# Scores five tiles ahead, value products in halves, and two clearings moved from VectorE to GpSimd

**Profiler page.** How to read it: one execution, slowest core, us unless ns; L and a number is a source line. 1 busy time by engine, 2 the same in 40 slices (tenths; PEclk the granted TensorE clock), 3 DMA queues, 4 the chain that set the end, 5 groups by cost and what they waited for, 6 DMA issues and landing times.

```text
span 2455.5 us, 46321 instructions
## 1 busy us (share of the span) xinstructions
PE 1961.0 (80%) x11286; PEld 1226.7 (50%) x11286; DVE 2286.7 (93%) x8657; ACT 1778.6 (72%) x3593; POOL 1940.0 (79%) x3140
## 2 busy tenths in 40 slices
PE   3775857788888888888888888888888888888877
PEld 1232335555555555555555555555555555555555
DVE  5664879999999999999999999999999999999996
ACT  2343657777787878777777777777877787778775
POOL 5731657888888888888888788888888888888885
PEclk9887979999999999999999999999999999999999
DMA  1000100000000000000000000000000000000000
GB/s 36 15 6 22 31 5 3 3 12 3 13 2 13 2 13 2 13 2 11 2 13 2 2 13 2 13 2 13 2 13 2 13 2 13 0 13 2 12 3 14
DMA packets 30736, 22.07 MB, mean 9 GB/s; under 512 B 14229, under 2 KB 27291, under 8 KB 30683
## 3 DMA queue, kind: packets, MB, share of 16 engines
q1 hardware_dynamic: 26996, 18.72, 2.9%
q0 software_dynamic: 2048, 2.10, 0.4%
q10 hardware_dynamic: 1639, 0.65, 0.1%
HBM read 15.03 MB, written 2.10 MB: 7 GB/s over the span
## 4 chain that ended last, share of the span: by engine, by line
DVE 56%; PE 12%; issue 7%; POOL 6%; ACT 4%; DVEq 1%; POOLq 0%; SPq 0%; DMA 0%; ACTq 0%
DVE c_largest L1716 15%; DVE c_left L1714 14%; DVE c_left_lesser L1706 6%; DVE c_greater L1704 5%; DVE c_greater L1677 5%; DVE c_greater L1708 5%; DVE c_largest L1718 5%; PE c_ps_o L1138 4%; PE c_ps_s L1119 3%; PE c_ps_t L1126 2%; ACT c_scores L1359 1%; POOL c_lesser L1539 1%; ACT c_expT L1374 1%; PE c_ps_f L1168 1%; POOL c_masked L1638 1%
## 5 line engine op out<-in xcount | busy, mean ns | idle before, releaser
L1138 PE MATMUL c_ps_o<-c_expT,room 128*33 128x128 f32 x5120 | 656.6, 275 | 338.7 <-ACT c_expT L1374 336.6
L1138 PEld LDWEIGHTS c_ps_o<-c_expT,room 128*33 128x33 f32 x5120 | 519.1, 111 | 583.0 <-ACT c_expT L1374 559.3
L1638 POOL TENSOR_TENSOR c_masked<-c_scores,c_masked 128x516 f32<-128x516 f32 x512 | 655.6, 1280 | 27.5 <-ACT c_masked L1364 22.9
L1364 ACT ACTIVATE c_masked<-c_scores,c_shift 128x516 f32<-128x516 f32 x512 | 371.8, 726 | 284.3 <-POOL c_shift L1631 282.8
L1119 PE MATMUL c_ps_s<-c_kT,room 128*128 128x512 f32 x1024 | 547.5, 617 | 1.4 <-ACT c_scores L1359 1.4
L1714 DVE MATCH_REPLACE8 c_left<-c_largest,c_left 128x274 f32<-128x274 f32 x1024 | 435.5, 425 | 0.0
L1716 DVE MAX8 c_largest<-c_left 128x8 f32<-128x274 f32 x1024 | 434.7, 425 | 0.0
L1539 POOL TENSOR_TENSOR c_lesser<-c_both,c_greater 128x258 int32<-128x258 int32 x512 | 375.3, 733 | 59.7 <-DVE c_greater L1677 0.4
L1369 ACT ACTIVATE c_masked<-c_masked,c_shift 128x516 f32<-128x516 f32 x512 | 370.5, 724 | 46.2 <-POOL c_masked L1638 45.3
L1374 ACT ACTIVATE c_expT<-c_ps_t 128x640 f32<-128x640 f32 x512 | 357.1, 698 | 26.6 <-PE c_ps_t L1128 25.9
L1359 ACT ACTIVATE c_scores<-c_ps_s 128x512 f32<-128x512 f32 x512 | 301.1, 588 | 100.3 <-PE c_ps_s L1119 96.3
(11 more groups left out here) (238 smaller groups left out, 2685.2 us busy)
## 6 DMA issues: line engine op xcount, KB each, us to landing
c_w_routed<-in_w_routed SPq DMA_DIRECT2D x64, 129.0 KB, 2.0
c_x_in<-normedT SPq DMA_DIRECT2D x32, 130.0 KB
e_w<-in_w_experts SPq DMA_DIRECT2D x32, 97.0 KB, 1.9
room<-mem_v SPq DMA_DIRECT2D x128, 0.5 KB
out<-c_result SPq DMA_DIRECT2D x15, 128.0 KB, 2.0
hidden<-in_table,token_ids POOLq DMA_INDIRECT x64, 2.5
beta<-in_betas ACTq DMA_DIRECT2D x1, 256.0 KB
gamma<-in_gammas SPq DMA_DIRECT2D x1, 256.0 KB
```

The costliest lines, as they stand in the source:

```text
L1138: last = nc.tensor.matmul(ps_o[0:HV, j * P:(j + 1) * P], vals[u][:, c, :], expT[j % 2][:, c, :], start=(c == 0), stop=(c == T))
L1364: nc.scalar.activation(masked[j % 2][:, :], scores[u][:, j, :], ACT.Relu, scale=-STEEP, bias=shift[:, j, 1:2]).then_inc(dropped, 1)
L1638: nc.gpsimd.tensor_tensor(masked[j % 2][:, :], scores[u][:, j, :], masked[j % 2][:, :], ALU.subtract) \
```

**Old kernel.**

- time, median of 3 runs: 2459.93 us (2459.33 to 2460.76)
- the profiled execution's own time, its span: 2457.3 us, 2455.5 us
- busy: VectorE, TensorE, GpSimd, ScalarE: 2286.7, 1961.0, 1940.0, 1778.6 us
- chain that ended last, by engine: VectorE 56%, TensorE 12%, issue 7%, GpSimd 6%, ScalarE 4%
- embedding gathers, issue to landing: 2.5 us, median of 64
- granted TensorE clock, mean: 0.97

**Reference program.**

```python
h = _L0_tok_ref(x, L0_tok_W)
h = h + _L0_attn_ref(_layernorm(h), L0_attn_Wq, ...)
h = h + _L0_ffn_ref(_layernorm(h), L0_ffn_Wr, ...)          # experts
h = h + _L1_attn_ref(_layernorm(h), L1_attn_w_qkv, ...)
h = h + _L1_ffn_ref(_layernorm(h), L1_ffn_route_id, ...)

def _L1_attn_ref(x, w_qkv, b_qkv, w_proj, b_proj, scale, mem_k, mem_v):
    qkv = (x @ w_qkv + b_qkv).reshape(b, n, 3, h, hd).transpose(2, 0, 3, 1, 4)
    q, k, v = (qkv[0], qkv[1], qkv[2])
    k = jnp.concatenate([k, jnp.broadcast_to(mem_k, (b, h, m, hd))], axis=2)   # 512 + 4 keys
    v = jnp.concatenate([v, jnp.broadcast_to(mem_v, (b, h, m, hd))], axis=2)
    scores = jnp.einsum('bhnd,bhsd->bhns', q, k) * hd ** (-0.5) * scale
    scores = jnp.where(diag, neg, scores)
    vk = jax.lax.top_k(scores, 32)[0][..., -1:]
    scores = jnp.where(scores < vk, neg, scores)
    attn = jax.nn.softmax(scores, axis=-1)
    out = jnp.einsum('bhns,bhsd->bhnd', attn, v)
    return out.transpose(0, 2, 1, 3).reshape(b, n, h * hd) @ w_proj + b_proj
```

**Modification.** Three things are done. The two memsets of the rows under the features go from VectorE in the setup phase to GpSimd at the start of the experts phase, and TensorE waits for them before its first expert product. In the second attention, TensorE makes one score tile in each step, tile 0 of a head in the last step of the head but one before it; the value products for two heads are made as tiles 0 and 1 behind a transpose and tiles 2 and 3 in the next step, instead of all four together. GpSimd scales the first four heads' outputs in steps 19, 23, 25 and 27 instead of 19, 21, 22 and 23.

```diff
@@ -133,7 +133,7 @@
         sem = lambda name: take(nc.alloc_semaphore(name))
         loaded, cleared, made = sem("loaded"), sem("cleared"), sem("made")
         ids_loaded, gathered = sem("ids_loaded"), sem("gathered")
-        mixed, scaled, copied, ones_set = sem("mixed"), sem("scaled"), sem("copied"), sem("ones_set")
+        mixed, scaled, copied = sem("mixed"), sem("scaled"), sem("copied")
         block = ctx.enter_context(nc.Block())
         loads = [
             (wq[:, :], a["L0_attn_Wq"]),
@@ -190,7 +190,7 @@
         def _(pe):
             pe.wait_ge(loaded, 16 * len(loads))
             nc.tensor.matmul(ps_mix[:, :], wq[:, :], wk[:, :], start=True, stop=True).then_inc(mixed, 1)
-            pe.wait_ge(scaled, 5)
+            pe.wait_ge(scaled, 4)
             for head in range(H):
                 last = nc.tensor.matmul(ps_mem[:, head, :], w_qT[:, head, :], mem_kT[:, head, :], start=True, stop=True)
             last.then_inc(mixed, 1)
@@ -210,15 +210,11 @@
         def _(dve):
             nc.vector.memset(t["mix_qk"][0:D, D:P], 0.0)
             nc.vector.memset(t["mix_qk"][D:P, 0:D], 0.0)
-            nc.vector.memset(t["normedT"][D:P, :], 0.0).then_inc(scaled, 1)
-            dve.wait_ge(scaled, 1)
-            nc.vector.memset(t["normedT"][D:D + 1, :], 1.0).then_inc(ones_set, 1)
-            dve.wait_ge(ones_set, 1)
             dve.wait_ge(loaded, 16 * len(loads))
 
             nc.vector.tensor_scalar(q_scale[:, :], q_scale[:, :], HD ** -0.5, None, ALU.mult).then_inc(scaled, 1)
             nc.vector.tensor_scalar(mem_scale[:, :], mem_scale[:, :], HD ** -0.5, None, ALU.mult).then_inc(scaled, 1)
-            dve.wait_ge(scaled, 3)
+            dve.wait_ge(scaled, 2)
             wq_part = t["w_q"][:, :].rearrange("p (h c) -> p h c", h=H)
             nc.vector.tensor_tensor(wq_part, wq_part, spread(q_scale[:, :], HD), ALU.mult).then_inc(scaled, 1)
             nc.vector.tensor_tensor(mem_kT[:, :, :], mem_kT[:, :, :], spread(mem_scale[:, :], M), ALU.mult) \
@@ -227,7 +223,7 @@
             for l in range(2):
                 nc.vector.tensor_tensor(t["w_shared"][:, l, 0:HID], t["w_shared"][:, l, 0:HID], t["ident"][:, :],
                                         ALU.add).then_inc(scaled, 1)
-            dve.wait_ge(scaled, 7)
+            dve.wait_ge(scaled, 6)
 
 
 def attention0(nc, a, t):
@@ -637,7 +633,7 @@
         shift_ready = sem("shift_ready")
         yT_ps, yT_sb = sem("yT_ps"), sem("yT_sb")
         x3_ready, x3T_ps, x3T_saved = sem("x3_ready"), sem("x3T_ps"), sem("x3T_saved")
-        vals_cleared = sem("vals_cleared")
+        vals_cleared, below_set = sem("vals_cleared"), sem("below_set")
         chain = sem("chain")
         gate = {e: sem(f"gate_{e}") for e in ("pool", "act", "dve", "pe")}
         block = ctx.enter_context(nc.Block())
@@ -707,6 +703,7 @@
             pe.wait_ge(gate_in, 16)
             nc.tensor.matmul(ps_gates, t["ones_row"][:, :], gate_row[:, :], start=True, stop=True).then_inc(gates_ps, 1)
             pe.wait_ge(ready, 1)
+            pe.wait_ge(below_set, 2)
             pe.sem_inc(y_ps, 2)
             for v in range(2):
                 products(v, v, 1)
@@ -913,6 +910,10 @@
                     nc.gpsimd.tensor_tensor(shift[:, tiles], neg_mean[:, tiles], rstd[1][:, tiles], ALU.mult) \
                         .then_inc(shift_ready, 1)
 
+            nc.gpsimd.memset(t["normedT"][D:P, :], 0.0).then_inc(below_set, 1)
+            pool.wait_ge(below_set, 1)
+            nc.gpsimd.memset(t["normedT"][D:D + 1, :], 1.0).then_inc(below_set, 1)
+            pool.wait_ge(below_set, 2)
             pool.sem_inc(h_saved, 1)
             with pool.Fori(0, PAIRS) as n:
                 hidden = t["hidden"][:, bass.ds(n * TILES, TILES), :]
@@ -1099,16 +1100,17 @@
                 nc.tensor.matmul(ps_f[:, :], t["w_q"][:, four], x, start=True, stop=True).then_inc(q_ps, 1)
                 nc.tensor.matmul(ps_s[1][:, :], t["w_k"][:, four], x, start=True, stop=True).then_inc(k_ps, 1)
 
-            def project_values(b, hh, first=False):
+            def project_values(b, hh, tiles=range(T), first=False):
 
                 x = t["normedT"][0:D + 1, 0:S] if first else x_in[hh // 4]
                 if not first:
                     pe.wait_ge(staged[hh // 4], b * 16 + 16)
                 two = t["w_vm"][:, hh:hh + 2, :].rearrange("p h c -> p (h c)")
-                for j in range(T):
+                for j in tiles:
                     last = nc.tensor.matmul(ps_v[:, OW + j * 2 * VM:OW + (j + 1) * 2 * VM],
                                             x[:, j * P:(j + 1) * P], two, start=True, stop=True)
-                last.then_inc(values_ps, 1)
+                if T - 1 in tiles:
+                    last.then_inc(values_ps, 1)
 
             def score(b, hh, j):
 
@@ -1276,19 +1278,14 @@
                 n, u, turns = b * H + hh, hh % 2, b * (H // 2) + hh // 2 + 1
                 first_batch, first = first, first and hh == 0
                 last_batch = last
-                ahead = not (last and hh >= H - 2)
+                two_more = not (last and hh >= H - 2)
                 last = last and hh == H - 1
-                if not last:
-                    score(b, hh + 1, 0)
-                if not first:
-                    apply(n - 1, 1 - u, T - 1)
-                if not last:
-                    score(b, hh + 1, 1)
-                turn_over(n, 0)
-                side(b, hh * T, first_batch, last_batch)
-                for j in range(1, T):
-                    if not last and j + 1 < T:
+                for j in range(T):
+
+                    if j + 1 < T and not last:
                         score(b, hh + 1, j + 1)
+                    elif j + 1 == T and two_more:
+                        score(b, hh + 2, 0)
                     if j == 1:
                         pe.wait_ge(v_copied, n + 1)
                         if not last:
@@ -1297,11 +1294,16 @@
                             queries_first(n - 1).then_inc(v_ps, 1)
                         else:
                             pe.sem_inc(v_ps, 1)
-                    if ahead and u == 0 and j + 1 == T:
+                    if j == 3 and u == 0 and two_more:
+                        project_values(b + (hh + 2) // H, (hh + 2) % H, (2, 3))
+                    if j:
+                        apply(n, u, j - 1, turns)
+                    elif not first:
+                        apply(n - 1, 1 - u, T - 1)
+                    turn_over(n, j)
+                    if j == 2 and u == 0 and two_more:
                         pe.wait_ge(v_copied, n + 2)
-                        project_values(b + (hh + 2) // H, (hh + 2) % H)
-                    apply(n, u, j - 1, turns)
-                    turn_over(n, j)
+                        project_values(b + (hh + 2) // H, (hh + 2) % H, (0, 1))
                     side(b, hh * T + j, first_batch, last_batch)
 
             pe.sem_inc(pv_done, O_CREDIT)
@@ -1310,6 +1312,7 @@
             pe.sem_inc(v_ps, 1)
             for j in range(T):
                 score(0, 0, j)
+            score(0, 1, 0)
             pe.wait_ge(made, 2)
             for hh in range(H):
                 head(0, hh, first=True)
@@ -1620,8 +1623,8 @@
             def side(b, at, first):
                 if not first:
                     ffn_step(b - 1, at)
-                if at in (19, 21, 22, 23):
-                    scale_head(b, 0, (19, 21, 22, 23).index(at))
+                if at in (19, 23, 25, 27):
+                    scale_head(b, 0, (19, 23, 25, 27).index(at))
 
             def head(b, hh, first=False, last=False):
                 n, u = b * H + hh, hh % 2
```

**After the run.** Run time went down by 0.82%.

The changed kernel took 2440.73 us (median of 4 runs, 2439.84 to 2441.35), the kernel before beside it 2460.35 us (4 runs). The ratio is 0.9918, with a 95% interval of 0.9901 to 0.9935: 19.6 us less.

A forecast was written before the change was run, and what follows sets the result against it. The prediction took VectorE's top-32 search to set the pace in the last phase. From 2459.9 us, -13 (second attention), -5 (setup) and +3 (routing) gave 2445 us, 8 times in 10 within 2438 to 2454.

The forecast's parts named there:

- -13 us for the second attention: Second attention: giving tile 0 the other tiles' lead recovers about three quarters of VectorE's 17.1 us idle, 13 us.
- Main cause: Second attention: tile 0 is multiplied four tiles ahead of its search, tiles 1 to 3 five; ScalarE's score copy waits 94.2 us.
- three quarters of the 17.1 us: Second attention: share of VectorE's idle time expected back, 13 us; the rest may stay because ScalarE also waits for transposes.
- setup term: Setup: without VectorE's second clearing the last ScalarE copy runs near 14.3, the last gather ends the phase near 16: 5 us less.
- routing term: Routing: GpSimd's clearings start near 210.9 and end near 226, making TensorE's first expert product 3 us late.
- The memset's price: Routing: 7.5 us for each 8192-column GpSimd memset, taken as close to VectorE's 6.88.
- the path: Routing: the clearings' end near 226 delays TensorE's first expert product from 222.88, and that 3 us delay lengthens the kernel.
- The other side of the prediction: Routing: GpSimd memset no faster than its add, 20 us each; products 28 us late, kernel about 2470 us; chance of slower 0.06.

**Why the prediction was right on the total and wrong on two of its terms.**

The predicted 2445 us (2438 to 2454) holds the measured 2440.73 us, and faster was right. But the terms were -13 us for the second attention, -5 us for the setup and +3 us for the routing; by the traces they were about -24 us (the span is 16.0 us shorter although this phase starts 7.9 us later), -5.1 us and +12.7 us. Two errors of about 10 us each cancelled, so that the total came out this close was luck; the direction and the main cause were not.

**Main cause, predicted as such.** The gain comes from the order of the scores in the second attention. Before, the first score tile of a head was multiplied only four tiles ahead of VectorE's search, behind a side job of TensorE, and all 19 of VectorE's waits between 500 and 2440 us are for such a first tile. With that order alone changed the kernel took 2434.6 us against 2458.2 us, 23.5 us less, and VectorE's waits for a fresh tile, 17.1 us in 19 waits before, were gone. With the value halves and the later scalings alone it took 2451.8 us, 6.4 us less, and 12.8 us of the waits remained.

**The size of that term was wrong: about 24 us, not 13.** The step that failed is that only three quarters of the 17.1 us would come back, because ScalarE also waits for the transposes. All of it came back: these waits are gone, VectorE's idle time in this phase fell by 16.3 us between the two traces, and in the whole run ScalarE's waits fell from 96.3 to 2.2 us for the scores and from 25.9 to 8.3 us for the transposes. The prediction also counted idle time alone. VectorE's busy time in the phase fell by 8.6 us too, 6.5 us of it in the operation that pairs the two halves of a score tile (512 times in the run, mean 430 ns before and 416 ns after). It is longer beside some of GpSimd's operations. One of the slowest of before overlaps a GpSimd addition over the same scores; the timeline has start, duration, engine:

```profile
1278.39 0.64 POOL L1531 TENSOR_TENSOR c_both<-c_scores 128x258 int32<-128x258 int32 x1
1278.48 0.84 DVE L1677 TENSOR_TENSOR c_greater<-c_scores 128x258 f32<-128x258 f32 x1
```

Sorted by what GpSimd runs beside them, three of its operations make a pairing longer than its usual 0.41 us: that addition (beside 76 pairings before and 21 after), the scaling of a head's outputs (32 and 16) and the additions of the feed-forward layer (29 and none). What these pairings took above 0.41 us fell from 12.2 to 5.1 us in the whole run, nearly all of the difference. The new order of the scores alone takes away the meetings of the first and the third kind (19 and none), the later scalings with the value halves those of the second (17). Late tiles are not the reason: 20 of the 21 pairings that VectorE had waited for took 0.43 us.

**The setup term was right.** It was -5 us because the embedding gathers, and not the memory keys, would end the phase once VectorE's clearings are gone. So it is: ScalarE's last copy runs at 13.59 us (forecast near 14.3, where 21.08 - 6.88 gives 14.2), the last gather is issued at 13.11 us, and the next phase begins at 17.17 instead of 22.25 us.

**The routing term was wrong: 12.7 us, not 3.** The memset's price was well estimated: 6.92 us each, against 7.5 us. The step that failed is the path. The prediction had TensorE wait for the end of the clearings; but they ended at 218.96 us, 11.5 us before the first expert product. In fact VectorE, which computes the routing, was stopped by them. A tensor_scalar of 64x16 elements that took 0.17 us before took 6.88 us, until GpSimd's first memset ended, and one of 16x8 took 5.76 us, until the second did. With the clearings' move as the only change the first expert product came at 230.4 us instead of 222.9 and the kernel was slower, 2466.1 against 2461.0 us. With the clearings whole and in place, but VectorE's operations written as tensor_tensors, none took above 0.2 us and the whole change ran in 2430.8 us. There the first expert product waited for the second clearing, as the prediction had it, and started at 219.0 us. So the move cost 5 to 8 us net only through the form of a few tiny operations; without that no cost is left to see, and whether the move then pays is not clear of the noise (2430.8 us against 2432.9 with the clearings left on VectorE).

The Trainium skill, page "SBUF — State Buffer", section "Who interferes with whom", says that GpSimd's SBUF port pair is VectorE's second one, that whichever takes it first holds it for the whole instruction, that tensor_scalar can enter a mode that needs the pair while tensor_reduce on this chip can't, and that a tensor_tensor with two SBUF inputs contends only with GpSimd operations that read. The ports themselves are in no trace, but the times agree: 6.88 us for the tensor_scalar and 0.15 us for the reduction (which reads PSUM here) beside the same kind of memset, 0.17 us for the tensor_tensor beside it, and 0.84 instead of 0.41 us for the pairing, which has two inputs, beside a GpSimd addition that reads. One set of rows does not agree with a hold for the whole instruction: 15 pairings of the kernel before lie wholly inside a GpSimd tensor_tensor of 128x4 elements that reads too and takes some 1.05 us, and they take 0.40 us.

**The other side of the prediction did not come.** It had a slow GpSimd memset (20 us each) cost 28 us; the memset ran at VectorE's speed (6.92 and 6.88 us).

**What to carry to other kernels.**

Look for the one tile whose lead over its consumer is shorter than the others', and give it the same lead: when the pace-setting engine's waits all begin at that tile, the whole idle time can come back, and some busy time with it. Before moving a long memset to GpSimd, list what VectorE does beside it: a tiny tensor_scalar on a critical path can be held for the whole memset, while in this case a tensor_tensor, a reciprocal and a reduction ran on. Check the terms of a sum against the trace even when the total fits, since here a loss of 5 to 8 us was hidden under a larger gain.

**What was not expected of the hardware.**

A GpSimd memset that only writes stopped VectorE's tensor_scalars of 64x16 and 16x8 elements for 6.88 and 5.76 us, while a reduction and a reciprocal beside the second memset took 0.15 us. The held time counts as busy time of the held operation, so no wait in the profile shows it. Cut into memsets of 0.52 us, the clearings held the first two tensor_scalars for about one memset at most (0.47 and 0.67 us), so the hold lasts one instruction and VectorE gets its turn between two of them.

In the kernel with the clearings in pieces the granted clock of TensorE in the second attention was 0.97 instead of 0.99, TensorE was busy for 1637.2 us between 500 and 2400 us instead of 1613.1 us, and the phase took 7.7 us longer with the same instructions; all four runs of that kernel had a mean clock of 0.950 to 0.953, where the changed kernel's had 0.962 to 0.964. The two levels are 1.2 and 2.4 GHz, so a mean of 0.97 means a larger share of the time at the lower one; what set it off stays open.
